# Convolution with two channels on the two halves of TensorE's rows, without table copies, and a last stage on x1 with its two parts side by side

## The edit

Two channels are convolved at a time. One stands on partitions 0 to 63 and the other on 64 to 127, each with its own table of 64 rows, and a lag is now 64 steps, so there are 16 lags. The high and low x of a channel lie side by side, so that one matmul takes the high table over both (up to 256 columns), and another takes the low table over the high x (up to 128 columns): 64 matmuls with 64 rows for two channels. The two channels write to different banks. The product with low x lands in columns of its own; ScalarE copies it out (`low_y`), and VectorE adds it to the other half before the masked copy. `copy_rows` is gone. The table ring holds 8 pairs in place of 10 channels, and the order of the jobs between chunks is shifted somewhat.

In the last stage the high and low x1 of one batch entry stand side by side as 128 columns of a matmul's weights. `turn_back` and `down` then go entry by entry with one matmul for each time block, and the transposed high and low parts land on the two halves of the partitions, where ScalarE copies one entry and VectorE the other. The products with W become matmuls with 64 output rows, the low ones with 64 contracted rows too. The fp32 mixing goes over 128 rows; its next one is issued at the end of the pair before.

```diff
...
-TS = 10
+TS = 8
 HALF = P // 2
 TW = L + HALF
-K_AT = (None, None, 1, 3)
-K_AFTER = (None, None, 5, 13)
+LAGS = L // HALF
 XHS = 3
-CONV_BANKS = 3
-K_BANK = 3
+CONV_BANKS = 4
+K_BANK = 7
...
-    m.x_back = sb("x_back", [P, XBS, XC, JB], F32)
+    m.x_back = sb("x_back", [P, XBS, BANK_CH, 2 * JB], F32)
     m.xt = sb("xt", [P, XS * XC // BANK_CH, JB, BANK_CH], F32)
-    m.xh = sb("xh", [P, XHS, XC, JB], F16)
-    m.xl = sb("xl", [P, XHS, XC, JB], F16)
+    m.xhl = sb("xhl", [P, XHS, 2, BANK_CH, 2 * JB], F16)
+    m.xh, m.xl = m.xhl[:, :, 0, :, :], m.xhl[:, :, 1, :, :]
+    m.y = sb("y", [P, 2, JB, BANK_CH], F32)
...
-    m.x1h = sb("x1h", [P, J, B, H], F16)
-    m.x1l = sb("x1l", [P, J, B, H], F16)
+    m.x1 = sb("x1", [P, J, B, 2, H], F16)
+    m.x1h, m.x1l = m.x1[:, :, :, 0, :], m.x1[:, :, :, 1, :]
...
-    halves = m.toep[:, 2:4, :, :].rearrange("p s t a -> p s (t a)")
-    m.xnh, m.xnl = halves[:, :, 0:L], halves[:, :, L:2 * L]
+    m.xn = m.toep[:, 2:4, :, :].rearrange("p s t a -> p s (t a)")[:, :, 0:2 * L].rearrange("p s (b t) -> p s b t", b=2)
...
-        def conv_bank(n):
-            return ps[:, n % CONV_BANKS, :]
+        def conv_banks(n):
+
+            return ps[:, 2 * n % CONV_BANKS:2 * n % CONV_BANKS + 2, :].rearrange("p s (i a t) -> p (s i) a t", i=2, a=2)
+
+        def conv_part(n, part):
+            return conv_banks(n)[:, :, part, :].rearrange("p h t -> p t h")
...
-                def load_toeplitz(h):
-
-                    if h >= TS:
-                        sp.wait_ge(conv_done, h - TS + 1)
-                    rows = loaded_rows(h)
-                    sp.dma_start(m.toep[rows, h % TS, :, :].rearrange("p t s -> p (t s)"),
-                                 bass.AP(m.k_rows.tensor, (h * KPAD + 1) * 2, [[2, HALF], [1, 2 * TW]])
-                                 ).then_inc(toep_loaded[h % TS], 16)
+                def load_toeplitz(q):
+
+                    if q >= TS:
+                        sp.wait_ge(conv_done, q - TS + 1)
+                    for side, h in enumerate(channels(q)):
+                        sp.dma_start(m.toep[HALF * side:HALF * (side + 1), q % TS, :, :].rearrange("p t s -> p (t s)"),
+                                     bass.AP(m.k_rows.tensor, (h * KPAD + 1) * 2, [[2, HALF], [1, 2 * TW]])
+                                     ).then_inc(toep_loaded[q % TS], 16)
...
+                def low_y(n):
+
+                    act.wait_ge(conv_done, 2 * (n + 1))
+                    if n >= 2:
+                        act.wait_ge(x1_ready, n - 1)
+                    S.activation(m.y[:, n % 2, :, :], conv_part(n, 1), ACT.Copy).then_inc(y_low, 1)
...
-                    S.activation(m.xnh[:, p % 2, :], turned(p), ACT.Copy).then_inc(xnh_ready, 1)
-
-                high_turned(0)
+                    S.activation(m.xn[:, p % 2, 0, :], turned(0), ACT.Copy).then_inc(xn0_ready, 1)
...
-                def copy_rows(h):
-
-                    dve.wait_ge(toep_loaded[h % TS], 16 * (h // TS + 1))
-                    low = m.toep[0:HALF, h % TS, HALF:TW, :].rearrange("p t s -> p (t s)")
-                    high = m.toep[HALF:P, h % TS, 0:L, :].rearrange("p t s -> p (t s)")
-                    to, of = (low, high) if upper(h) else (high, low)
-                    V.tensor_copy(to, of).then_inc(table_copied, 1)
...
                 def keep(n):
 
-                    dve.wait_ge(conv_done, BANK_CH * (n + 1))
+                    dve.wait_ge(conv_done, 2 * (n + 1))
+                    dve.wait_ge(y_low, n + 1)
+                    V.tensor_tensor(m.y[:, n % 2, :, :], conv_part(n, 0), m.y[:, n % 2, :, :], ALU.add).then_inc(y_ready, 1)
                     chunk = n * BANK_CH // XC
                     if chunk < XS:
                         dve.wait_ge(first_x_loaded[chunk], 16)
                     else:
                         dve.wait_ge(x_loaded[chunk % XS], 16 * (chunk // XS))
-                    V.copy_predicated(x_chunk(n), m.mask[:].rearrange("p j b h -> p (j b) h"),
-                                      conv_bank(n).rearrange("p (h t) -> p t h", h=BANK_CH)).then_inc(x1_ready, 1)
+                    dve.wait_ge(y_ready, n + 1)
+                    V.copy_predicated(x_chunk(n), m.mask[:].rearrange("p j b h -> p (j b) h"), m.y[:, n % 2, :, :]).then_inc(x1_ready, 1)
...
-                for h in range(0, BANK_CH):
-                    copy_rows(h)
...
-                    following = range(BANK_CH * (n + 1), BANK_CH * (n + 2)) if n + 1 < CHUNKS else ()
-                    for h in following[:1]:
-                        copy_rows(h)
                     keep(n)
...
-                    for h in following[1:]:
-                        copy_rows(h)
...
+                    low_x1(n)
...
-                def low_turned(p):
-                    dve.wait_ge(xnh_ready, p + 1)
-                    V.tensor_tensor(m.xnl[:, p % 2, :], turned(p), m.xnh[:, p % 2, :], ALU.subtract).then_inc(xnl_ready, 1)
...
+                def keep_second(p):
+                    dve.wait_ge(turned_back, p + 1)
+                    if p >= 2:
+                        dve.wait_ge(mixed_done, p - 1)
+                    V.tensor_copy(m.xn[:, p % 2, 1, :], turned(1)).then_inc(xn1_ready, 1)
+
+                def keep_z(p):
                     dve.wait_ge(z_done, p + 1)
                     if p:
                         dve.wait_ge(q_done, p)
-                    V.tensor_tensor(m.zf[:], ps_z, const(m, "z_scale"), ALU.mult).then_inc(zf_ready, 1)
-
-                dve.wait_ge(ql_cleared, 1)
-                scale_z(0)
-                low_turned(0)
+                    V.tensor_copy(m.zf[:], ps_z).then_inc(zf_ready, 1)
+
+                def scale_q(p):
+                    dve.wait_ge(q_done, p + 1)
+                    V.tensor_tensor(m.qf[:], ps_q, const(m, "q_scale"), ALU.mult).then_inc(qf_ready, 1)
...
-                def convolve(h):
-
-                    if h % XC == 0:
-                        pe.wait_ge(xl_ready, h // XC + 1)
-                    n = h // BANK_CH
-                    if h % BANK_CH == 0 and n >= CONV_BANKS:
-                        pe.wait_ge(x1_ready, n - CONV_BANKS + 1)
-                    pe.wait_ge(table_copied, h + 1)
-                    base = HALF if upper(h) else 0
-                    to = conv_bank(n)[:, (h % BANK_CH) * JB:(h % BANK_CH + 1) * JB]
-                    slot = h // XC % XHS
-                    for d in range(J):
-                        cols = slice(base + P * d, base + P * (d + 1))
-                        for part, xs in ((0, m.xh), (0, m.xl), (1, m.xh)):
-                            last = PE.matmul(to[:, d * B:JB], m.toep[:, h % TS, cols, part], xs[:, slot, h % XC, 0:JB - d * B],
-                                             start=(d == 0 and part == 0 and xs is m.xh), stop=(d == J - 1 and part == 1))
+                def convolve(q):
+
+                    n = q // 2
+                    if q % BANK_CH == 0:
+                        pe.wait_ge(xl_ready, q // BANK_CH + 1)
+                    if q % 2 == 0 and n >= 2:
+                        pe.wait_ge(y_ready, n - 1)
+                    pe.wait_ge(toep_loaded[q % TS], 32 * (q // TS + 1))
+                    slot, i = q // BANK_CH % XHS, q % BANK_CH
+                    for d in range(LAGS):
+
+                        first = d // 2
+                        cols = slice(HALF * d, HALF * d + P)
+                        of = slice((1 - d % 2) * JB, (2 - d % 2) * JB - first * B)
+                        for part in ((0, 1) if d == 0 else (1, 0)):
+                            for side in range(2):
+                                rows = slice(HALF * side, HALF * (side + 1))
+                                to = conv_banks(n)[:, 2 * side + q % 2, :, first * B:JB]
+                                xs = m.xhl[rows, slot, :, i, of]
+                                if part:
+                                    to, xs = to[:, 0, :], xs[:, 0, :]
+                                last = PE.matmul(to, m.toep[rows, q % TS, cols, part], xs, start=(d == 0 and part == 0),
+                                                 stop=(d == LAGS - 1 and part == 0))
                     last.then_inc(conv_done, 1)
...
                 def turn_back(p):
 
                     if p == 0:
                         pe.wait_ge(ident_ready, 1)
-                    if p >= 2:
-                        pe.wait_ge(xnl_ready, p - 1)
-                    for j in range(J):
-                        for xs, start in ((m.x1h, True), (m.x1l, False)):
-                            last = PE.matmul(turned(p)[:, j * P:(j + 1) * P], xs[:, j, 2 * p:2 * p + 2, :].rearrange("p b h -> p (b h)"),
-                                             m.ident[:], start=start, stop=not start)
+                    else:
+                        pe.wait_ge(xn0_ready, p)
+                        pe.wait_ge(xn1_ready, p)
+                    for b in range(2):
+                        for j in range(J):
```

(135 more changed lines are left out.)

132 lines of the change are left out of this document (65 added, 67 removed).

## The computation

```python
# x: (128, 64, 1024); four layers, each added to x
y = causal_convolution(x * mask, K) + x * mask * D[:, None]   # K: (64, 1024), mask from the row's length
x = x + y * mask
x = x + einsum("bnr,bor->bno", einsum("bni,bri->bnr", x, B1[ids1]), A1[ids1])   # rank 16
x = x + einsum("bnr,bor->bno", einsum("bni,bri->bnr", x, B2[ids2]), A2[ids2])   # rank 16
x = x + einsum("bct,bcd->bdt", x, W[ids3]) + transpose(bias[ids3])              # 64 x 64
```

## Where the time went without the edit

| | before |
|---|---|
| time, median of 3 | 226.88 us (224.67 to 235.11) |
| profiled execution, its own time | 225.69 us |
| its span on the slowest core | 223.9 us (all cores 221.1 to 223.9) |
| granted TensorE clock, mean of each core | 0.873 to 0.892 |
| PE busy | 134.8 us, 2352 matmuls |
| DVE busy | 169.0 us |
| ACT busy | 70.7 us |
| POOL busy | 72.1 us |
| shares of the chain that ended last | DVE 51%, PE 30%, issue 8%, ACT 4% |

### One profiled run, no edit

One profiled execution on the slowest core, in us unless ns is written; L12 is line 12 of the kernel. 1 busy time (PEld: TensorE's weight loads), 2 busy tenths in 40 slices (PEclk: granted clock), 3 DMA queues, 4 the chain that ended last, 5 costly groups with the idle time before them and its releaser, 6 DMA issues.

```text
span 223.9 us, 5425 instructions; the slowest of 8 cores (221.1 to 223.9 us)
## 1 busy us (share of the span) xinstructions
PE 134.8 (60%) x2352; PEld 117.3 (52%) x2352; DVE 169.0 (75%) x275; ACT 70.7 (32%) x106; POOL 72.1 (32%) x65
## 2 busy tenths in 40 slices
PE   0000100631486519948694996857967399999982
PEld 0000000631486519948694996747966386556640
DVE  1899796999939993999499799699899824554441
ACT  2135053006401831254322224213331134334441
POOL 1578794665681096050063053080000000000000
PEclk9999999995558555996999599997999859999998
DMA  4996149725798635999999999997530001222233
GB/s 106 247 341 154 40 163 217 179 32 149 204 259 205 161 100 121 264 236 236 227 191 273 276 188 257 228 235 177 161 95 3 0 3 74 113 97 94 98 136 145
DMA packets 14010, 36.31 MB, mean 162 GB/s; under 512 B 5346, under 2 KB 5538, under 8 KB 13986
## 3 DMA queue, kind: packets, MB, share of 16 engines
q1 hardware_dynamic: 8850, 25.49, 44.6%
q0 software_dynamic: 2992, 10.23, 16.7%
q10 hardware_dynamic: 2144, 0.25, 0.9%
HBM read 31.47 MB, written 4.49 MB: 161 GB/s over the span
## 4 chain that ended last, share of the span: by engine, by line
DVE 51%; PE 30%; issue 8%; ACT 4%; POOL 2%; DMA 1%; ACTq 1%; SPq 0%; DVEq 0%
DVE toep L687 16%; PE ps L841 8%; DVE a_hl L728 5%; PE ps L939 5%; DVE xt L707 4%; PE ps L897 4%; PE ps L860 3%; PE ps L909 3%; DVE x1l L712 3%; DVE k_rounded L627 3%; DVE k_cu L650 2%; PE ps L944 2%; PE ps L925 2%; PE ps L943 2%; DVE work L574 1%
## 5 line engine op out<-in xcount | busy, mean ns | idle before, releaser
L841 PE MATMUL ps<-xh,toep 128*128 128x128 f16 (+7 forms) x1024 | 72.7, 211 | 28.0 <-DVE toep L687 25.2
L841 PEld LDWEIGHTS ps<-xh,toep 128*128 128x128 f16 x1024 | 68.3, 108 | 29.9 <-issue 15.2
L841 PE MATMUL ps<-xl,toep 128*128 128x128 f16 (+7 forms) x512 | 69.5, 211 | 0.1
L687 DVE COPY toep<-toep 64x2048 f16<-64x2048 f16 x64 | 52.5, 820 | 1.9
L841 PEld LDWEIGHTS ps<-xl,toep 128*128 128x128 f16 x512 | 51.8, 108 | 0.2 <-issue 0.2
L819 PE MATMUL ps<-k_v,k_u 128*32 128x32 f32 x128 | 2.6, 243 | 49.2 <-DVE k_v L656 49.2
L819 PEld LDWEIGHTS ps<-k_v,k_u 128*32 128x32 f32 x128 | 2.1, 153 | 49.4 <-issue 26.9
L480 ACT ACTIVATE x1h<-xt 128x512 f16<-128x512 f32 x16 | 10.0, 628 | 42.3 <-DVE xt L707 42.2
L707 DVE COPY_PREDICATED xt<-mask,ps 128x512 f32<-128x512 uint8 x16 | 11.8, 738 | 14.4 <-PE ps L841 14.1
L351 POOL TENSOR_TENSOR xl<-x_back,xh 128x1024 f16<-128x1024 f32 x8 | 17.2, 2145 | 1.2 <-ACT xh L432 1.1
L370 POOL DMA_DIRECT2D xt<-in_x x5 | 3.0, 608 | 42.0 <-DVE x1l L712 42.0
(11 more groups left out here) (134 smaller groups left out, 313.6 us busy)
## 6 DMA issues: line engine op xcount, KB each, us to landing
toep<-k_rows SPq DMA_DIRECT2D x64, 272.0 KB, 6.9
out<-toep SPq DMA_DIRECT2D x8, 512.0 KB, 2.7
x_back<-in_x_back POOLq DMA_DIRECT2D x6, 512.0 KB, 9.5
xt<-in_x POOLq DMA_DIRECT2D x5, 512.0 KB, 8.2
xt<-in_x SPq DMA_DIRECT2D x3, 512.0 KB, 9.7
x_back<-in_x_back SPq DMA_DIRECT2D x2, 512.0 KB, 6.8
const<-in_consts SPq DMA_DIRECT2D x1, 288.0 KB
mix<-in_consts SPq DMA_DIRECT2D x1, 256.0 KB
```

The source lines that it names most:

```text
L687: V.tensor_copy(to, of).then_inc(table_copied, 1)
L841: last = PE.matmul(to[:, d * B:JB], m.toep[:, h % TS, cols, part], xs[:, slot, h % XC, 0:JB - d * B], start=(d == 0 and part == 0 and xs i ...
```

## Timing with the edit

Change in run time: -4.0%.

The changed kernel takes 217.67 us (median of 4, 216.98 to 218.43); the kernel before takes 226.69 us beside it (median of 4, 224.67 to 235.11). The ratio is 0.960, with an interval of 0.956 to 0.965: 9 us faster, where 29 were forecast.

What follows compares the result with a forecast made beforehand. With VectorE's copies gone, DMA loads were to bound the kernel, ending the convolution near 152 us: 226.88 less 25 us there and 3.5 us in the last stage gives about 198 us, range 186 to 216.

Steps and rivals of the forecast that it cites:

- VectorE's copies: Convolution: 64 table copies of 820 ns, 52.5 us, hold the matmuls 25.2 us; without them VectorE loses about 40 us, stops limiting.
- the 16 additions: Convolution, VectorE: additions that the change brings, put at 0.75 us each.
- Overlap of matmuls on different rows: Convolution: two channels' matmuls overlap, as on separate column strips (128 of 243 ns fill 2.6 us), keeping work near 89 us.
- the case without overlap: Convolution: 2048 matmuls at 58 ns take 119 us, each pair costs a microsecond more, about 233 us; slower given 0.08.
- The end of the convolution near 152 us: Convolution: ends there, where the last stage began at 178.53 us, set by DMA; some 25 us gained.
- the DMA floor: Loads ahead of the outputs: about 32 of 36.31 MB at 239 GB/s take 134 us, plus gaps at the start.
- 89 were forecast for the convolution alone: TensorE in the convolution: at most 1536 matmuls at 58 ns, 89 us, with the other matmuls between.
- The last stage: Last stage: a pair falls from 4.74 to 4.3 us, 3.5 us gained over eight pairs.

## Review

### Why the prediction was wrong

The direction was right and the size a third of the forecast: 198 us predicted, 217.67 measured.

- **VectorE's copies: right that the matmuls waited for them, wrong that VectorE would then stop being the limit.** The 64 copies of 820 ns are gone, and TensorE's 25.2 us of waiting for them too. But VectorE was to lose about 40 us and lost 22.9 (169.0 to 146.1 us busy): the 16 additions cost 11.0 us, near the forecast, but the masked copies grew by 6.7 us (738 to 1158 ns each), and the making of `mix` and `iw` by 6.5 us. TensorE still waits 25.0 us for VectorE between the start of the convolution and the last stage, against 40.9 before.
- **Overlap of matmuls on different rows: right.** 2048 matmuls are busy 66.4 us in all, where at the old 58 ns each (23.80 us for 410) they would have taken 119, and TensorE as a whole 89.37 us from 42 us to the end of the convolution, against 92.62 before. In the last stage's timeline after, four 64 by 64 matmuls of 512 columns start within 0.01 us:

```profile
186.15 0.40 PE L967 MATMUL ps<-toep,iwl 64*64 64x512 f16 x1
186.16 0.40 PE L969 MATMUL ps<-a_hl,ql 64*64 64x512 f16 x1
186.16 0.40 PE L967 MATMUL ps<-toep,iwl 64*64 64x512 f16 x1
186.16 0.40 PE L969 MATMUL ps<-a_hl,ql 64*64 64x512 f16 x1
```

  The Trainium skill, "TensorEngine Tiling (Array Packing)", Key Properties, says that different tiles of the array can load weights and multiply in parallel; this trace agrees. The row that I drew the overlap from did not show it by itself: 128 matmuls of 243 ns fill 2.6 us on separate column strips, but 1024 of 211 ns on the whole array also fill only 72.7 us. (For the case without overlap I had put 233 us; a microsecond more for each of eight pairs makes it 235.)
- **The end of the convolution near 152 us, set by the DMA floor, 25 us gained: this step failed.** The floor was 134 us of loads at 239 GB/s and 18 us for gaps at the start, for which no row stood. The loads' last packet ended at 159.4 us, some 7 us later. But TensorE did not end with the loads: the last stage began at 176.08 us in place of 178.53, and 2.45 us were gained (152 would have been 26.5). I had taken the loads for a limit that TensorE would follow at its own pace, with VectorE out of the way. From 42 us on it was busy for 89.37 us, with the convolution and all the other matmuls, where 89 were forecast for the convolution alone; and it stood idle for the other 44.6 of the 134 us, 19.6 of them for late instructions and 25.0 for VectorE. The forecast had put both at nothing.
- **The last stage: right in direction, too small.** I forecast 4.3 us a pair and 3.5 us in all; it is 3.96 us a pair, and 6.65 us in all. That is most of what the change gained, and 3 us of the miss in the convolution are hidden by it.

**The main cause.** TensorE's instructions arrive late while the loads fill the DMA queues, and this took back what the shorter waits for VectorE gave: those fell by 15.9 us (40.9 to 25.0), and idle time with no wait in the program rose by 16.9. In the changed kernel TensorE stands 19.6 us during the convolution with no such wait, against 2.7 us before (15.8 to 21.6 us on the eight cores, against 0.8 to 6.3), in gaps of up to 4.5 us that break off jobs in the middle; every gap of over 1 us has a 16 KB packet of instructions that ends 1.4 to 1.8 us before the matmuls go on. With the bulk of the Toeplitz loads cut, and as many instructions, these gaps fell to 3.8 us and the time to 210.75 us. With the fourth group's products later besides, cutting the loads took the kernel from 218.37 to 206.48 us; with the full bytes loaded again, but 960 of 1088 columns awaited and read by no matmul, it was 217.76 us and the gaps 20.9 us. In the old kernel the waits for the copies covered this: with most of those copies cut to 16 elements, and the waits for them halved (25.2 to 12.5 us), its gaps rose from 2.7 to 13.2 us, and it took 213.85 us.

The Trainium skill, "Runtime: NRT & Kernel Launch", Instruction fetch mechanics, says that an engine's instructions are refilled in 16 KiB blocks of 256 by a DMA queue of its own, and that the cost of crossing a block is mostly hidden. The blocks are seen here (22 packets, 0.36 MB); that their cost is hidden holds for the kernel before (2.7 us), and not for this one (19.6 us).

**The rivals.** The change also brought waits by the order of its jobs: 8.4 us for the first chunk's addition, and 10.5 us before the table products of the fourth group of channels, of which 4.7 were there before. Taking the first away by itself left 219.95 us, the second 218.37 us: other idle time grew in their place. Only with the loads cut was the second worth something, 4.3 us. So the late instructions are the first limit, worth 7 us by themselves and 11.9 with the second out of the way, and VectorE's work and its order a second one behind it; the forecast had neither. What stays open is how much of the remaining 8 us to the forecast (206.48 against 198) is order: TensorE still waits 30.6 us for VectorE there, and the last stage begins at 165.19 us and not at 152. Whether a full DMA bandwidth limit lies between is open too, since the cut took bytes away. And how the loads make the packets late is not shown step by step: from start to end a packet takes 0.9 to 1.4 us up to 150 us in the changed kernel, and the same with the loads cut alone, so it is more its start that comes late.

### What to carry to other kernels

When a wait is taken away, ask what else it gave time to: here TensorE's instructions came in while it waited for copies. A stretch of many short matmuls under full DMA queues needs its instruction bytes counted, about 16 KB for 128 matmuls with their weight loads, and idle time that no wait explains is to be looked up beside the queue of instruction loads. A floor worked out from bytes says when the loads end, not when the engine behind them ends.

### What the runs showed of the hardware that I had not expected

Loads that no matmul waits for can slow TensorE: tables of 1088 columns, of which no matmul waits for or reads 960, cost 11.3 us against tables of which 64 columns are loaded (217.76 against 206.48), with instruction gaps of 20.9 us against 4.4. After a late packet of instructions has ended, it takes 1.3 to 1.8 us more until the next matmul, in all 50 gaps of over 1 us on the eight cores of the changed kernel. And with the queues nearly idle, from 160 to 172 us (DMA share 0.02), TensorE went through 389 matmuls, three blocks of 128, with a single such gap, of 0.31 us.
